# The elu and the residual sum of layer 0, with the exponential added in place by GpSimd and the minus one taken off later

## What was changed

VectorE's first instruction now writes `xs` directly. GpSimd adds `ez` to `xs` in place, one turn behind its own multiplications, and `ez` has two buffers. The tile `xn`, ScalarE's copy of it, and VectorE's copy of the statistics are gone. The minus one is taken off `xs` by ScalarE, in seven passes of 896 elements in the second dense layer, after the windows in question have been normalised. ScalarE's and GpSimd's turns are unrolled.

```diff
@@ -215,7 +215,7 @@
         wide = tabf[:, 2 * P * KC:2 * P * KC + WIDE]
         acc = area[:, 0:NW * ACC].rearrange("p (w c) -> p w c", c=ACC)
         rinv = sb("rinv", [P, NW])
-        ez = area[:, RING_B:RING_B + HR * D].rearrange("p (t c) -> p t c", t=HR)
+        ez = area[:, RING_B:RING_B + 2 * HR * D].rearrange("p (h t c) -> p h t c", h=2, t=HR)
 
 
         wsb = sb("wsb", [P, 2, P])
@@ -232,8 +232,6 @@
         a_sb = sb("a_sb", [P, 3])
         bias_sb = sb("bias_sb", [P, P])
         wa = sb("wa", [P, 3])
-        xn = area[:, NW * ACC + HR * D:NW * ACC + 2 * HR * D].rearrange("p (t c) -> p t c", t=HR)
-        xn_stats = sb("xn_stats", [P, HR, 6])
         rhs1 = sb("rhs1", [P, TS])
         c_all = sb("c_all", [P, 1])
 
@@ -393,7 +391,9 @@
         z_exp = sem("z_exp")
         z_down = sem("z_down")
         x_new = sem("x_new")
-        x_kept = sem("x_kept")
+        x_sum = sem("x_sum")
+        x_lower = sem("x_lower")
+        turn_read = sem("turn_read")
         msg_done = sem("msg_done")
         msg_sum = sem("msg_sum")
         msg_ready = sem("msg_ready")
@@ -746,11 +746,19 @@
             nc.gpsimd.iota(wide[:, :], pattern=[[1, WIDE]], base=0, channel_multiplier=0,
                            allow_small_or_imprecise_dtypes=True).then_inc(iotas, 1)
 
-            @turns(pool, NW // HR)
-            def _(i):
-                w = ds(i * HR, HR)
+            def add_ez(i):
+                w = slice(i * HR, (i + 1) * HR)
+                pool.wait_ge(z_exp, i + 1)
+                pool.wait_ge(x_new, i + 1)
+                nc.gpsimd.tensor_tensor(xs[:, w, :], xs[:, w, :], ez[:, i % 2, :, :], ALU.add).then_inc(x_sum, 1)
+
+            for i in range(NW // HR):
+                w = slice(i * HR, (i + 1) * HR)
                 nc.gpsimd.tensor_tensor(acc[:, w, 0:D], acc[:, w, 0:D],
                                         rinv[:, w].unsqueeze(2).to_broadcast([P, HR, D]), ALU.mult).then_inc(z_ready, 1)
+                if i >= 1:
+                    add_ez(i - 1)
+            add_ez(NW // HR - 1)
 
 
             for t in range(HR):
@@ -1152,19 +1160,20 @@
             link(v.tensor_scalar(ln_d[:, :], acc[:, :, C_ONE], 0.0, 1e-12, ALU.is_equal, ALU.mult))
             link(v.tensor_tensor(ln_d[:, :], ln_d[:, :], acc[:, :, C_ONE], ALU.add))
             v.reciprocal(rinv[:, :], ln_d[:, :]).then_inc(rinv_made, 1)
-            for i in range(NW // HR):
+            def add_positive(i):
                 w = slice(i * HR, (i + 1) * HR)
-                since(dve, x_kept, i)
                 dve.wait_ge(z_ready, i + 1)
                 dve.wait_ge(x_again[i], 32 if i == NW // HR - 1 else 16)
-                link(v.scalar_tensor_tensor(xn[:, :, :], acc[:, w, 0:D], 0.0, xs[:, w, :], ALU.max, ALU.add))
-                dve.wait_ge(z_exp, i + 1)
-                link(v.scalar_tensor_tensor(xn[:, :, :], ez[:, :, :], -1.0, xn[:, :, :], ALU.add, ALU.add))
-                v.sem_inc(x_new, 1)
+                v.scalar_tensor_tensor(xs[:, w, :], acc[:, w, 0:D], 0.0, xs[:, w, :], ALU.max, ALU.add).then_inc(x_new, 1)
+
+            add_positive(0)
+            for i in range(NW // HR):
+                if i < NW // HR - 1:
+                    add_positive(i + 1)
+                dve.wait_ge(x_sum, i + 1)
                 for t in range(HR):
-                    bn = v.bn_stats(xn_stats[:, t, :], xn[:, t, :])
-                link(bn)
-                link(v.tensor_copy(stats[:, w, :], xn_stats[:, :, :]))
+                    bn = v.bn_stats(stats[:, i * HR + t, :], xs[:, i * HR + t, :])
+            link(bn)
             variances()
             scales(2)
 
@@ -1193,6 +1202,7 @@
 
 
             dve.wait_ge(tables, 128)
+            dve.wait_ge(x_lower, NW // HR)
             dve.wait_ge(iotas, 6)
             pairs = xs[:, :, :].rearrange("p (w t) d -> p w (t d)", t=2)
             def mark_edges(i, g):
@@ -1397,21 +1407,23 @@
             steps_of(BOTH + TURNS_B - 1, 1)
             steps_of(BOTH + TURNS_B, 1, range(REST_B - CAP))
 
-            @turns(act, NW // HR)
-            def _(i):
-
+            for i in range(NW // HR):
                 act.wait_ge(z_ready, i + 1)
-                since(act, x_new, i)
-                s.activation(ez[:, :, :], acc[:, ds(i * HR, HR), 0:D], ACT.Relu, scale=-1.0).then_inc(z_down, 1)
+                since(act, x_sum, i - 1)
+                s.activation(ez[:, i % 2, :, :], acc[:, i * HR:(i + 1) * HR, 0:D], ACT.Relu, scale=-1.0).then_inc(z_down, 1)
                 act.wait_ge(z_down, i + 1)
-                s.activation(ez[:, :, :], ez[:, :, :], ACT.Exp, scale=-1.0).then_inc(z_exp, 1)
-                act.wait_ge(x_new, i + 1)
-                s.copy(xs[:, ds(i * HR, HR), :], xn[:, :, :]).then_inc(x_kept, 1)
+                s.activation(ez[:, i % 2, :, :], ez[:, i % 2, :, :], ACT.Exp, scale=-1.0).then_inc(z_exp, 1)
             act.wait_ge(var_ready, 2)
             s.activation(ln_d[:, :], ln_v[:, :], ACT.Sqrt).then_inc(std_ready, 1)
             act.wait_ge(ln_ready, 2)
+            def lower(i):
+
+                s.activation(xs[:, ds(i * HR, HR), :], xs[:, ds(i * HR, HR), :], ACT.Copy, bias=-1.0).then_inc(x_lower, 1)
+
             for t in range(HR):
                 norm_turn(2, t, 0)
+            act.wait_ge(h_ready, NW + HR)
+            lower(0)
 
             def messages(i, last=False):
                 for t in range(HR):
@@ -1419,6 +1431,10 @@
                     s.activation(msg_o[:, t, :], msg_o[:, t, :], ACT.Relu).then_inc(msg_ready, 1)
                     if not last:
                         norm_turn(2, t, i + 1)
+                if not last:
+                    act.wait_ge(h_ready, NW + (i + 2) * HR)
+                    act.sem_inc(turn_read, 1)
+                    lower(i + 1)
             turns(act, NW // HR - 1)(messages)
             messages(NW // HR - 1, True)
 
```

## What the kernel has to compute

```python
h = jnp.maximum(_layernorm(x, axis=-1), 0.0)
# layer 0: attention over 100,000 edges; h_local is the normalised sum, 6250 x 128
h_local = segment_sum(edge_e[:, None] * W_h_j, src) / e_rowsum
x = x + jax.nn.elu(h_local)              # elu(z) = max(z, 0) + exp(min(z, 0)) - 1
h = jnp.maximum(_layernorm(x, axis=-1), 0.0)
# layer 1: eight dense products, then a sum over edges
msgs = jax.nn.relu(einsum('ni,rio->rno', h, weight)[edge_type, src] + bias)
x = x + segment_sum(msgs, dst)
```

## Where the time went without the edit

| what | before |
|---|---|
| time, median of three runs | 2876.18 us (2875.88 to 2876.23) |
| the profiled execution's own time | 2877.06 us |
| its span in the profile | 2875.2 us |
| busy: TensorE, VectorE, ScalarE, GpSimd | 60%, 56%, 32%, 68% |
| the seven turns, from GpSimd's first multiplication to the first instruction after the last statistics | 1690.26 to 1727.87 us |
| second dense layer, from its first product to the start of the last eight matmuls (48th window) | 1731.87 to 1820.48 us |
| the second dense layer's weights have landed (from the chain: load issued at 1696.22, 6.72 us) | 1702.94 us |
| longest wait of VectorE between layer 1's dense part and its edge sums | 10.43 us, for a DMA |

### Profiler output for the unedited kernel

The page is one execution under the profiler, slowest core; times in us unless marked ns, Lnnn a source line. Parts: engine busy times, 40 slices in busy tenths (PEclk is TensorE's granted clock), DMA queues, the critical chain, the costliest instruction groups (busy, mean ns, idle before and its releaser), DMA issues.

```text
span 2875.2 us, 60106 instructions
## 1 busy us (share of the span) xinstructions
PE 1737.3 (60%) x13156; PEld 1445.8 (50%) x13157; DVE 1600.4 (56%) x6216; ACT 909.1 (32%) x2495; POOL 1953.8 (68%) x2209
## 2 busy tenths in 40 slices
PE   2764533444468787776888839555565555555554
PEld 1542433333356666665666624355455555555554
DVE  6755211111167677676666677565656665656564
ACT  1621322222256666666777757200000000000000
POOL 0676777777777666665888830377777777777774
PEclk8866655665589999999999979777777777777786
DMA  3022222222244434342333325422222222222225
GB/s 82 24 51 62 50 54 53 53 53 52 52 129 116 109 100 112 99 115 75 91 91 96 97 58 231 158 54 55 54 55 55 54 55 54 55 54 55 54 54 79
DMA packets 388249, 219.26 MB, mean 76 GB/s; under 512 B 275426, under 2 KB 354182, under 8 KB 388006
## 3 DMA queue, kind: packets, MB, share of 16 engines
q1 hardware_dynamic: 335650, 112.14, 17.0%
q0 software_dynamic: 52480, 105.88, 13.2%
HBM read 133.75 MB, written 87.42 MB: 77 GB/s over the span
## 4 chain that ended last, share of the span: by engine, by line
PE 29%; issue 24%; DVE 21%; POOL 15%; DVEq 5%; SPq 2%; DMA 1%; ACT 0%; POOLq 0%; ACTq 0%
PE bank L1431 28%; POOL rows_d L721 14%; DVE onehots L1094 6%; DVE xs L1215 4%; DVEq L411 3%; DVE area L1117 3%; DVE onehots L1207 2%; DVE sc_b L1098 1%; DVE work L991 1%; DVEq L1117 1%; PE bank L1585 1%; SPq L503 1%; DVE cap_b L1107 1%; DVE work L1035 1%; DVEq L1215 0%
## 5 line engine op out<-in xcount | busy, mean ns | idle before, releaser
L721 POOL DMA_INDIRECT rows_d<-area,idx_a x832 | 861.8, 1036 | 338.6 <-issue 309.6
L764 POOL DMA_INDIRECT area<-msg_d,rec_c x808 | 765.0, 947 | 378.4 <-issue 242.8
L1431 PE MATMUL bank<-area,onehots 128*128 128x128 f32 x3232 | 577.6, 356 | 457.0 <-DVE onehots L1207 226.3
L1431 PEld LDWEIGHTS bank<-area,onehots 128*128 128x128 f32 x3232 | 547.5, 266 | 487.8 <-issue 482.9
L1431 PE MATMUL bank<-table,work 128*128 x5430 | 543.3, 235 | 109.9 <-DVE lr_b L1100 59.8
L1431 PEld LDWEIGHTS bank<-table,work 128*128 128x128 bf16 x5430 | 421.0, 100 | 237.4 <-issue 150.8
L1215 DVE TENSOR_TENSOR xs<-xs,bank 128x256 f32 x808 | 338.3, 419 | 230.6 <-PE bank L1431 115.7
L1351 ACT ACTIVATE onehots<-work,cap_b 128x128 f32<-128x128 bf16 x978 | 303.4, 390 | 163.9 <-DVE cap_b L1107 161.9
L1207 DVE TENSOR_SCALAR onehots<-table,rel_c 128x256 f32<-128x256 f32 x808 | 250.4, 371 | 143.5 <-PE bank L1431 126.0
L1431 PE MATMUL bank<-xs,onehots 128*128 128x130 f32 x1956 | 278.9, 296 | 73.7 <-DVE area L1117 71.3
L734 POOL TENSOR_SCALAR work<-iota_cb,rel_b 128x128 bf16<-128x128 bf16 x450 | 262.6, 605 | 76.6 <-issue 38.0
(11 more groups left out here) (214 smaller groups left out, 1412.2 us busy)
## 6 DMA issues: line engine op xcount, KB each, us to landing
xs<-rows_d SPq DMA_DIRECT2D x489, 132.0 KB
msg_d<-area SPq DMA_DIRECT2D x49, 512.0 KB, 2.6
rec_a<-rec_d SPq DMA_DIRECT2D x832, 2.5 KB
rows_d<-area,idx_a POOLq DMA_INDIRECT x832
rec_c<-rec_d SPq DMA_DIRECT2D x808, 2.5 KB
area<-msg_d,rec_c POOLq DMA_INDIRECT x808
out_x<-xs SPq DMA_DIRECT2D x1, 3072.0 KB
xs<-in_x SPq DMA_DIRECT2D x6, 448.0 KB, 6.6
```

The source lines that it names most:

```text
L721: nc.gpsimd.indirect_dma_start(out=rows_d[0:E + TAIL, :], out_offset=bass.IndirectOffsetOnAxis(ap=idx_a[:, j, c:c + 1], axis=0), in_=rows_ ...
L764: nc.gpsimd.indirect_dma_start(out=msg_c[:, g, j, :], out_offset=None, in_=msg_d[:, :], in_offset=bass.IndirectOffsetOnAxis(ap=rec_c[:, g, ...
L1431: return t_.matmul(o, l, r, start=start, stop=stop)
```

## Forecast, written ahead of the run

The seven turns bound the kernel there, by VectorE's work: 1690.3 + 1.7 + 27.7 + about 1.5 of waits = 1721.2 us against 1727.87, stated as 6.4 us less. Forecast 2869.8 us, range 2866.8 to 2873.8 us.

## Timing with the edit

The kernel needs nearly the same time, 0.2% less.

| | before | after |
|---|---|---|
| time, median of 16 runs each | 2876.0 us (2872.69 to 2878.57) | 2870.35 us (2863.35 to 2873.48) |
| the profiled execution's own time, its span | 2877.06, 2875.2 us | 2872.3, 2870.5 us |
| the seven turns (first GpSimd pass to first instruction after the statistics) | 1690.26 to 1727.87: 37.61 us | 1691.40 to 1722.93: 31.53 us |
| everything ahead of them, everything behind them | 1690.26, 1147.33 us | 1691.40, 1147.57 us |
| second dense layer, start of its first product to start of its last eight matmuls | 88.61 us | 88.25 us |

The ratio of the times is 0.998, with a 95% interval from 0.9973 to 0.9988: 5.65 us less by the medians. The stages account for the profiled spans: 6.08 us less in the turns, 1.14 us more ahead of them and 0.24 us more behind them make the 4.7 us between the spans.

The account below looks back on a forecast made before the run.

Parts of the forecast that it names:

- The bound of a turn: In the seven turns, VectorE's 7 x (2.5 + 1.45) = 27.7 us bounds, nearly level with GpSimd's fourteen passes, 24 to 30 us.
- The price of VectorE's remaining pass: In the turns, GpSimd works throughout, so VectorE's remaining two-operand pass stays at its slow price, about 2.5 us.
- What was taken out: One VectorE pass, the statistics copy and ScalarE's copy leave the turn, GpSimd gets a second pass; none priced separately.
- The minus one in the dense layer: Second dense layer: seven ScalarE passes of about 0.94 us fit in 2.1 us spare per seven windows, nothing lost.
- GpSimd's add at twice the price: In the turns, GpSimd's add costs 4.2 us, a turn 6.3 us, kernel about 2884 us; 0.06 for slower by over 0.2%.

## Looking back

### Why the prediction was right or wrong

**The main cause.** The kernel went from 2876.0 to 2870.35 us because the seven turns that make the new x went from 37.61 to 31.53 us. In these turns GpSimd scales the edge sums by their row sum, ScalarE makes the exponential, and VectorE makes the new x and its statistics. Of the 6.08 us, 4.97 come from what was cleared away around the arithmetic: the scratch tile with ScalarE's copy of it, the single buffer of the exponential, and VectorE's copy of the statistics. The same kernel with these gone but with the exponential still added by VectorE took 32.64 us in the turns, and 2869.28 us as a whole against 2877.55 for the kernel before in the same set. The add on GpSimd, which is what the change seems to be about, and the order one turn ahead that goes with it brought the other 1.11 us, by one profile of each kernel; the whole times don't tell these two kernels apart.

**The time.** I forecast 2869.8 us, 6.4 us less, and 2870.35 was measured, 5.65 less. The turns were to take 30.9 us and took 31.53. There was a slip in the sum: turns that end at 1721.2 us instead of 1727.87 are 6.67 us less, not 6.4, which would have made 2869.5 us. I gave 0.58 to a gain of over 0.2% and 0.36 to a change within 0.2%, and the measured gain lies on that border (0.196% by the medians).

**The bound of a turn: the step that failed.** I took VectorE's sum, a pass of 2.5 us and 1.45 us of statistics, as the bound, beside GpSimd's two passes. With the statistics left out of six turns the turns still started 4.22 us apart, and took 31.61 us. That the bound is an exclusion is what the other runs show. GpSimd's add (1.77 us), VectorE's two-operand pass (0.94) and GpSimd's multiplication (about 1.55) run one after another, though they sit on two engines. With VectorE's pass left out, the multiplication fell from 2.53 to 1.69 us and the turn to 3.37 us. With GpSimd's passes cut in two, VectorE's pass fell from 2.64 to 1.96 us: it is a wait for one GpSimd instruction and then its own work, not a slower pace. My sum came close to the measured turns by luck: 2.5 + 1.45 with some waits is nearly the same number as the three excluding passes, and the 2.5 us already held the wait for GpSimd.

The page "SBUF — State Buffer" of the Trainium skill, section "Who interferes with whom", states that VectorE and GpSimd share one pair of SBUF ports under an exclusive lock, held for the whole instruction, for VectorE's instructions in a two-port mode or with two SBUF inputs (these only against a GpSimd instruction that reads SBUF); the loser blocks fully. The traces agree with that rule in two places: the two-operand pass ends 0.94 us after the GpSimd pass that it waited for, and VectorE's copy of 42 elements took 0.18 us alone and 1.71 us beside GpSimd's work. That section counts copies among the instructions that can take the pair.

**The price of VectorE's remaining pass.** I said that it would stay near 2.5 us, as GpSimd would now work throughout. It took 2.64 us. The number held, for the wrong reason.

**What was taken out.** I counted the vanished VectorE pass, the statistics' copy and ScalarE's copy together and put no price on each. Before the change a turn behind GpSimd's last pass took 4.14 us and was held by two loops at once: VectorE's own passes, statistics and copy, and ScalarE's copy, relu and exponential between two of VectorE's second passes. Opening the first alone (the statistics' copy gone) left the turn at 4.14 us, opening the second alone (the scratch tile, ScalarE's copy and the single buffer gone) left 3.96, opening both gave 3.60. In the seven turns together that was 1.87, 1.05 and 4.97 us. Of the 2.05 us that only both together bring, 1.32 lie in the last four turns, where these loops hold; the other 0.73 lie beside GpSimd's passes, and how they arise there isn't shown turn by turn.

**The minus one in the dense layer.** I expected the seven ScalarE passes to be free, with 2.1 us spare in seven windows for one pass of 0.94. They took 0.95 us each, and the windows stayed 1.84 us apart. This held.

**GpSimd's add at twice the price**, the way to a slower end: it did not come. The add with two full operands took 1.77 us, the multiplication with its broadcast operand 1.69 where nothing held it up.

### What to carry to other kernels

When VectorE and GpSimd both work in a stage, add up all GpSimd passes and all of VectorE's passes over two SBUF operands (and its copies) as if they were on one engine, and leave passes like the statistics, which read one operand, out of that sum. It bounds the stage beside each engine's own sum. Moving such a pass from one to the other gained little here (1.11 us for seven, and a turn of 4.22 us where it was 3.60 with GpSimd done). Having fewer of them gains: with VectorE's remaining two-operand pass left out, the turns went from 31.53 to 25.95 us. And look for a second loop of nearly the same length before pricing the removal of a link: here two removals gave 1.87 and 1.05 us alone and 4.97 together, though not all of the surplus is the loops'.

### What the runs showed of the hardware

- A VectorE copy of 128 x 42 fp32 elements took 0.18 us alone and 1.59 to 1.71 us beside GpSimd's passes of 1.7 us.
- A VectorE pass over two operands that began 0.10 us ahead of a GpSimd pass took 1.09 us; the same pass took 2.50 us where it began 0.13 us behind the start of one.
- The statistics instruction, which reads one operand, was neither held up (1.44 to 1.46 us for seven, with GpSimd busy or idle) nor did it hold GpSimd up (1.69 us for a multiplication beside it).
- Cutting GpSimd's passes of 896 elements in two shortened VectorE's two-operand pass by 0.68 us, and yet a turn grew from 4.22 to 4.51 us.
